# Edge network: destination keys from TensorE, as one-hots times a loaded block of 128 nodes, in place of gathers by GpSimd

## The edit

The four gathers of `q` per group, their index copies and one of the two `q` buffers are gone. SyncE loads, for each tile, 128 consecutive rows of `table1q` from an offset read from `dst_t` into `near`, and the group's `dst` values, repeated over all partitions, into `dst_row`. VectorE compares `dst_row` with `node_of` into one-hots `hot_t` (`turn_hot`); TensorE multiplies them with `near` into bank 7 (`expand`, two matmuls of 256 columns at a time, twice per group); ScalarE copies the bank to `q` in two halves (`take_q`). Bank 7 is now shared by `turn_x` and `expand`. The messages are written over `y`, so `msg` is gone too.

```diff
-        table1q = dram("table1q", (NP, H * D))
+        table1q = dram("table1q", (NP + WIN, H * D))
...
-        q = [view(G * H * D, [G, H * D]) for _ in range(2)]
+        q = view(G * H * D, [G, H * D])
+        near = [view(G * H * D, [G, H * D]) for _ in range(2)]
+        dst_row = view(G * P, [G, P], dt=I32)
+        hot_t = view(G * P, [G, P])
...
-        msg = [view(G * H * D, [G * H, D]) for _ in range(2)]
...
+            link(V.tensor_tensor(node_of[:, :], dst_t[:, :], rel[:, :], ALU.subtract))
+            link(V.tensor_scalar(node_of[:, :], node_of[:, :], part_f[:, 0:1], None, ALU.add))
...
-            def product(k, s):
-
-                z = s % 2
+            def product(g, k, s):
+
                 dve.wait_ge(kv_in[s], 64 * (k + 1))
                 dve.wait_ge(keys_in[s], 16 * (k + 1))
-                dve.wait_ge(q_in[z], 64 * (2 * k + s // 2 + 1))
+                dve.wait_ge(q_out, 2 * (g + 1))
                 V.tensor_tensor(halves(pair[s][:, :, D:PAIR]), halves(pair[s][:, :, D:PAIR]),
-                                q[z].unsqueeze(2).to_broadcast([P, G, 2, H * D]), ALU.mult).then_inc(products, 1)
+                                q.unsqueeze(2).to_broadcast([P, G, 2, H * D]), ALU.mult).then_inc(products, 1)
+
+            def turn_hot(g):
+
+                dve.wait_ge(row_in, 16 * (g + 1))
+                after(dve, q_done, 2 * g)
+                V.tensor_tensor(hot_t, dst_row, node_of[:, bass.ds(g * G, G)].unsqueeze(2).to_broadcast([P, G, P]),
+                                ALU.is_equal).then_inc(hot_turned, 1)
...
                     dve.wait_ge(y_affine, 2 * (i - 3))
-                    after(dve, sums1, 2 * (i - 5))
-                    V.scalar_tensor_tensor(msg[z], y[z], 0.01, y[z], ALU.mult, ALU.max).then_inc(msg_ready, 1)
+                    V.scalar_tensor_tensor(y[z], y[z], 0.01, y[z], ALU.mult, ALU.max).then_inc(msg_ready, 1)
...
                 if inside or i + 1 < NG:
-                    product(k + (s + 1) // U, (s + 1) % U)
+                    product(i + 1, k + (s + 1) // U, (s + 1) % U)
+                if inside or i + 2 < NG:
+                    turn_hot(i + 2)
                 if now[3]:
+                    after(dve, sums1, 2 * (i - 4))
                     V.tensor_tensor(y[odd], o_sb[odd], root[:, Q:2 * Q].unsqueeze(2).to_broadcast([P, Q, D]),
...
+            def take_q(g, j):
+
+                act.wait_ge(q_done, 2 * g + j + 1)
+                after(act, products, g)
+                A.activation(q[:, 2 * j:2 * j + 2, :].rearrange("p t n -> p (t n)"), psum[:, 7, :],
+                             ACT.Copy).then_inc(q_out, 1)
...
                     sigmoid(1)
                     norm(i - 1, (s + 3) % U, odd, 3)
+                if inside or i + 1 < NG:
+                    take_q(i + 1, 0)
+                if now[1]:
                     sigmoid(2)
                 if now[2]:
                     after(act, chain2, C2 * (i - 3))
                     take_o(0)
+                if inside or i + 1 < NG:
+                    take_q(i + 1, 1)
                 if now[1]:
                     sigmoid(3)
...
+            def expand(g, at_z, count, j):
+
+                pe.wait_ge(near_in[at_z], count)
+                pe.wait_ge(hot_turned, g + 1)
+                if j == 0:
+                    after(pe, xt_ready, g)
+                else:
+                    pe.wait_ge(q_out, 2 * g + 1)
+                for t in range(2):
+                    last = M.matmul(psum[:, 7, t * H * D:(t + 1) * H * D], hot_t[:, 2 * j + t, :],
+                                    near[at_z][:, 2 * j + t, :], start=True, stop=True)
+                last.then_inc(q_done, 1)
...
+                more = inside or i + 1 < NG
+                loaded = 64 * (2 * k + (s + 1) // 2 + 1)
 
                 def turn_x():
                     pe.wait_ge(kv_in[s], 64 * (k + 1))
-                    after(pe, xt_ready, i)
+                    pe.wait_ge(q_out, 2 * (i + 1))
...
                     turn(1)
                     m_u(1)
+                if more:
+                    expand(i + 1, odd, loaded, 0)
                 if now[2]:
                     o_pair(0)
                 if now[1]:
                     turn(2)
                     m_u(2)
+                if more:
+                    expand(i + 1, odd, loaded, 1)
                 if now[4]:
                     clear_sums()
                     sums(0)
...
             def sweep1(g, s, idx):
                 z = s % 2
-                after(pool, q_in[z], 64 * (g // 2) if isinstance(g, int) else (g - z) * 32)
-                K.tensor_copy(idx_dst[z][:, :], dst_t[:, bass.ds(g * G, G)]).then_inc(dst_ready, 1)
                 after(pool, normed, Q * (g - 3))
                 after(pool, xt_turned, g - 3)
                 gather(pair[s][:, :, 0:ROW1], table1, idx, kv_in[s])
-                pool.wait_ge(dst_ready, g + 1)
-                after(pool, products, g - 1)
-                gather(q[z], table1q, idx_dst[z], q_in[z])
                 if not isinstance(g, int) or g >= 5:
                     affine(g - 5, 1 - z)
...
+                    if s == 0:
+                        held[:] = bases(SPE, dst_t[0:1, bass.ds(g * G, U * G)])
+                    after(sp, q_done, 2 * (g - 1))
+                    for t in range(G):
+                        sp.dma_start(near[s % 2][:, t, :], table1q[bass.ds(held[G * s + t], WIN), :]
+                                     ).then_inc(near_in[s % 2], 16)
+                    after(sp, hot_turned, g)
+                    sp.dma_start(dst_row.rearrange("p t n -> p (t n)"),
+                                 dst_lin[:, bass.ds(g * G * P, G * P)].to_broadcast([P, G * P])).then_inc(row_in, 16)
```

More of the change, by code:

```diff
@@ L26 @@
 ACTE = mybir.EngineType.Activation
+SPE = mybir.EngineType.SP
 P = 128
@@ L129, in gnn @@
         idx_src = [sb(f"idx_src{s}", [P, G], I32) for s in range(2)]
-        idx_dst = [sb(f"idx_dst{s}", [P, G], I32) for s in range(2)]
         idx_blk = [sb(f"idx_blk{r}", [P, U * G], I32) for r in range(2)]
@@ L263, in gnn @@
         assert top[0] <= ARENA + NC * D, top[0]
-        offs = rel[0:1, :].bitcast(I32)
+        offs = dst_t[32:33, :]
+        node_of = rel
         psum = ctx.enter_context(nc.psum_tensor("psum", [P, 8, 512], F32))
@@ L330, in gnn @@
         idx_ready = sem("idx_ready1")
-        dst_ready = sem("dst_ready1")
         kv_in = [sem(f"kv_in{s}") for s in range(U)]
@@ L340, in gnn @@
         xn_in = sem("xn_in")
-        q_in = [sem(f"q_in{s}") for s in range(2)]
         ea_in = [sem(f"ea_in{s}") for s in range(U)]
         products = sem("products")
+        row_in = sem("dst_row_in")
+        near_in = [sem(f"near_in{z}") for z in range(2)]
+        hot_turned = sem("hot_turned")
+        q_done = sem("q_done")
+        q_out = sem("q_out")
         stats1 = sem("stats1")
@@ L786, in sweep1 @@
                     gate_m(3)
-            product(0, 0)
+            turn_hot(0)
+            product(0, 0, 0)
+            turn_hot(1)
             steps(dve, sweep1, NG, 8, 4, spare=U)
@@ L1025, in _ @@
             held = []
-            steps(act, sweep1, NG, 8, 4)
+            for j in range(2):
+                take_q(0, j)
+            steps(act, sweep1, NG, 8, 4, spare=U)
             for i in range(NBLK):
@@ L1221, in sums @@
                             last = M.matmul(psum[:, half, bass.ds(held[G * s + t], WIN)],
-                                            msg[z][:, t * H + 2 * half:t * H + 2 * half + 2, :].rearrange("p h d -> p (h d)"),
+                                            y[z][:, t * H + 2 * half:t * H + 2 * half + 2, :].rearrange("p h d -> p (h d)"),
                                             onehot[z][:, t, :], start=False, stop=t == G - 1)
@@ L1249, in _ @@
             held = []
-            steps(pe, sweep1, NG, 8, 4)
+            for j in range(2):
+                expand(0, 0, 64, j)
+            steps(pe, sweep1, NG, 8, 4, spare=U)
             pe.wait_ge(added1, 3 * NG)
@@ L1418, in put @@
                 pool.sem_inc(reused, 1)
-            pool.wait_ge(filled, 16 * 2 * NC)
+            pool.wait_ge(filled, 16 * (2 * NC + 1))
             steps(pool, put, R, SU, u=SU, spare=2)
@@ L1467, in _ @@
                     sp.dma_start(adj_rows[:, c, half * HALF:(half + 1) * HALF], zeros).then_inc(filled, 16)
+            sp.dma_start(table1q[NP:NP + WIN, :], zeros[:, 0:H * D]).then_inc(filled, 16)
             dve_done("deg")
@@ L1528, in _ @@
                              stage[b % 2]).then_inc(t1_out[b % 2], 16)
-                sp.dma_start(table1q.rearrange("(p c) d -> p c d", c=NC)[:, c, :],
+                sp.dma_start(table1q[0:NP, :].rearrange("(p c) d -> p c d", c=NC)[:, c, :],
                              stage[b % 2][:, :, D:ROW1]).then_inc(t1_out[b % 2], 16)
@@ L1550, in edges @@
                                  a["edge_t"][:, bass.ds(g * G * P, G * P)]).then_inc(ea_in[s], 16)
+                    if s == 0:
```

(3 more changed lines are left out.)

## The computation

```python
dst = dst[argsort(dst)]                                       # src likewise, in setup_inputs

def _L1_gnn_ref(x, edge_index, edge_feature, Kv2v, ...):      # N, D, H = 6250, 64, 4
    src, dst = (edge_index[0], edge_index[1])
    for h in range(H):
        K_v = x @ Kv2v[h]
        V_v = x @ Vv2v[h]
        K_E = edge_feature @ Ke2v[h]
        V_E = edge_feature @ Ve2v[h]
        q_i = K_v[dst]                                        # the destination keys
        alpha = concatenate([q_i * K_v[src], q_i * K_E], axis=1) * scale
        gate = sigmoid(_ln(alpha, ln_g[h], ln_b[h]))
        m = concatenate([V_v[src], V_E], axis=1)
        m = (m @ Wu[h] + bu[h]) * gate
        m = _leaky(_ln(m @ Wm[h] + bm[h], mln_g[h], mln_b[h]))
        heads.append(segment_sum(m, dst, num_segments=n))
```

## The kernel as it stood

| what | us |
|---|---|
| time, median of 3 runs | 13159.97 (13154.08 to 13163.57) |
| the profiled execution's own time | 13158.91 |
| its span | 13156.9 |

### Its profile

The page is one execution under the profiler, slowest core; times in us unless marked ns, Lnnn a source line. Parts: engine busy times, 40 slices in busy tenths (PEclk is TensorE's granted clock), DMA queues, the critical chain, the costliest instruction groups (busy, mean ns, idle before and its releaser), DMA issues.

```text
span 13156.9 us, 180797 instructions
## 1 busy us (share of the span) xinstructions
PE 9381.5 (71%) x45190; PEld 5936.4 (45%) x45191; DVE 8319.4 (63%) x18767; ACT 6293.3 (48%) x12680; POOL 8771.8 (67%) x6219
## 2 busy tenths in 40 slices
PE   1344444444475888888888888888888888669997
PEld 0233333333223555555555555555555565323322
DVE  3233333333206888888888888888878887237896
ACT  0111111111103777777777777777777777006442
POOL 1688888888703888888888888888888888000000
PEclk9999999999997899989899889888998988889997
DMA  9766666666693334333344333433343433669663
GB/s 413 238 158 151 151 151 151 153 152 153 160 416 120 119 121 121 119 120 120 119 121 121 120 120 120 121 119 121 120 120 120 120 119 108 245 275 359 230 218 124
DMA packets 1232640, 2147.28 MB, mean 163 GB/s; under 512 B 346081, under 2 KB 768306, under 8 KB 1218675
## 3 DMA queue, kind: packets, MB, share of 16 engines
q1 hardware_dynamic: 838120, 1657.69, 36.7%
q0 software_dynamic: 390240, 484.27, 16.7%
q10 hardware_dynamic: 4144, 3.51, 0.1%
HBM read 1652.11 MB, written 492.84 MB: 163 GB/s over the span
## 4 chain that ended last, share of the span: by engine, by line
POOL 42%; issue 20%; PE 16%; DMA 9%; DVE 4%; ACT 3%; SPq 3%; POOLq 1%; ACTq 0%; DVEq 0%; PEldq 0%
POOL arena L1376 22%; POOL adj L1415 13%; POOL arena L1428 6%; PE psum L1287 5%; DMA arena<-adj 4%; SPq L1467 3%; DMA adj<-put_val,put_idx 3%; PE psum L1332 2%; ACT arena L978 2%; PE psum L1206 1%; POOL arena L1431 1%; PE psum L1138 1%; PE psum L1299 1%; PE psum L1221 1%; PE psum L1195 1%
## 5 line engine op out<-in xcount | busy, mean ns | idle before, releaser
L1415 POOL DMA_INDIRECT adj<-put_val,put_idx x1616 | 2638.8, 1633 | 828.9 <-issue 461.7
L978 ACT ACTIVATE arena<-arena 128x128 f32<-128x128 f32 x6464 | 2664.0, 491 | 457.3 <-DVE arena L775 302.6
L1117 PE MATMUL psum<-ke,arena 64*128 64x256 f32 x3232 | 1451.6, 640 | 1867.7 <-DMA arena<-in_edge_t 1867.7
L1376 POOL DMA_INDIRECT arena<-table1q,idx_dst x1616 | 2259.2, 1398 | 492.3 <-issue 492.3
L1376 POOL DMA_INDIRECT arena<-table,idx_blk x1616 | 1850.7, 1145 | 431.9 <-issue 374.9
L1117 PEld LDWEIGHTS psum<-ke,arena 64*128 64x128 f32 x3232 | 1041.6, 330 | 2277.3 <-issue 2010.4
L954 ACT ACTIVATE arena<-psum 128x512 f32<-128x512 f32 x808 | 482.4, 597 | 2906.0 <-PE psum L1117 2906.0
L1195 PE MATMUL psum<-arena,wvu 128*128 128x512 f32 x3232 | 1852.9, 658 | 0.0
L1206 PE MATMUL psum<-wm,arena 128*128 128x64 f32 x12928 | 1800.0, 298 | 0.0
L1206 PEld LDWEIGHTS psum<-wm,arena 128*128 128x128 f32 x12928 | 1683.7, 210 | 213.2 <-issue 174.7
L984 ACT ACTIVATE arena<-psum,cols 128x512 f32<-128x512 f32 x1616 | 1253.3, 776 | 1081.1 <-PE psum L1187 1081.0
(11 more groups left out here) (214 smaller groups left out, 11788.6 us busy)
## 6 DMA issues: line engine op xcount, KB each, us to landing
arena<-adj SPq DMA_DIRECT2D x192, 1568.0 KB, 12.4
arena<-adj SPq DMA_DIRECT2D x336, 896.0 KB, 4.7
kept_keys<-arena SPq DMA_DIRECT2D x404, 512.0 KB, 4.2
arena<-kept_keys SPq DMA_DIRECT2D x404, 512.0 KB
adj<-arena SPq DMA_DIRECT2D x98, 1568.0 KB, 40.4
arena<-in_edge_t SPq DMA_DIRECT2D x808, 128.0 KB, 6.6
kept_hot<-arena SPq DMA_DIRECT2D x404, 256.0 KB, 3.5
arena<-kept_hot SPq DMA_DIRECT2D x404, 256.0 KB, 2.7
```

Of the source, the lines that this page charges most:

```text
L978: A.activation(to, at_, ACT.Identity, bias=shift[z][:, n:n + 1], scale=rstd[z][:, n:n + 1]).then_inc(normed, 1)
L1117: last = M.matmul(psum[:, 2 + 2 * z + j, t * H * D:(t + 1) * H * D], edge0[z][:, 2 * j + t, :], ke[D:P, :], start=True, stop=True)
L1376: K.indirect_dma_start(out=dst[:, t, :], out_offset=None, in_=table, in_offset=bass.IndirectOffsetOnAxis(ap=idx[:, t:t + 1], axis=0)).then ...
L1415: K.indirect_dma_start(out=adj, out_offset=bass.IndirectOffsetOnAxis(ap=put_idx[s][:, j:j + 1], axis=0), in_=put_val[s][:, j:j + 1], in_of ...
```

## A guess before measuring

TensorE was to become the limit: 14.5 us busy, 2.0 us of matmuls and a 1.4 us wait give 17.9 us per group, 17.0 with over half the clock dips gone; about 170 us saved, 12990 us (12720 to 13360).

## Timing with the edit

The kernel now needs 2.8% more time.

| kernel | us, median | ratio to before, 95% interval |
|---|---|---|
| before | 13160.69 (13151.18 to 13169.75, 8 runs) | |
| after | 13522.31 (13512.18 to 13533.82, 8 runs) | 1.0275 (1.0264 to 1.0286) |

A forecast was written before the change was run, and what follows sets the result against it.

The forecast's parts named there:

- GpSimd sets the pace, and its gathers are worth much: Edge network, GpSimd: busy 15.0 of 17.4 us per group; four gathers leaving take about 6.8 us off, to some 10.5.
- VectorE 0.6 us more, ScalarE 1.2 us more, neither the limit: Per edge group: the compare brings VectorE to 14.7 us, two copies bring ScalarE to 13.9 us; TensorE is the limit.
- Four matmuls of 256 columns, 2.0 us: TensorE's added work per edge group: four matmuls at half of 1.02 us each, on top of 14.5 us busy.
- Its wait of 1.4 us remains, the wait for the messages goes. That gives 17.9 us, or 16.4 us with none of the dips left: TensorE per edge group: wait before the second turn stays, message wait goes; 17.9 us at unchanged clock, 16.4 without dips.
- Something over half of the dips gone, 17.0 us: TensorE's clock in the edge network: over half the dips vanish, 17.0 us per group, 0.4 us times 404 groups saved.
- The 1.5 us per group that the forecast gave to all dips: Edge network, TensorE: dips between 2.4 and 1.2 GHz cost some 1.5 us per group before the change.
- all dips might stay: Strongest case against, TensorE's clock: dips stay whatever the waits do, 17.9 us per group, 13360 us; slower given 0.32.

## Looking back

### Why the prediction was wrong

The forecast was 12990 us (12720 to 13360), faster; measured were 13522 us, 2.75% slower than before.

The main cause of the slowdown is a wait that the forecast left out. The expansion is a pair of matmuls, done twice per group, that makes the destination keys out of one-hots and loaded rows. It writes bank 7 of PSUM, which also takes the turned `x`. TensorE comes to it 1.26 us before ScalarE has emptied it, since ScalarE does a norm of 1.64 us first. TensorE works its list in order, so everything behind stands still too. With only ScalarE's copy put ahead of that norm, the changed kernel took 12639 us; with only TensorE's expansion put behind the next block of matmuls, 12662 us. Either is faster than the old kernel by 3.8 to 4.0%, so the wait and what hangs on it cost 861 to 883 us, more than the whole loss of 362.

**GpSimd sets the pace, and its gathers are worth much: right.** With three of the four gathers of destination keys left out of the old kernel and nothing in their place it took 12095 us, 1074 us less. GpSimd's load fell to 477 us in 1000, or 8.7 us per group; with its issue gaps of 53 us in 1000 that is 9.7 us, where 10.5 were forecast. The rest is mostly the source gather, which took 1.00 us instead of 1.15, four times per group.

**VectorE 0.6 us more, ScalarE 1.2 us more, neither the limit: right.** The compare took 0.68 us and the two copies 0.60 us each. Doing three quarters of the compare again left the time at 13512 us. VectorE was busy for 14.5 us per group and ScalarE for 13.9; forecast were 14.7, which is 14.6 by the forecast's own terms, and 13.9. ScalarE's two copies were not tried alone, but with them ScalarE was busy for 853 us in 1000 in the kernel of 12639 us and for 760 in the slow one, so it had room there.

**"Four matmuls of 256 columns, 2.0 us": near.** The chain of waits shows 0.86 us for a pair at the full clock, so 1.7 us. With half of them left out a group at the full clock was 0.85 us shorter.

**"Its wait of 1.4 us remains, the wait for the messages goes. That gives 17.9 us, or 16.4 us with none of the dips left": this is the step that failed.** A dip is a stretch of TensorE at the lower clock, 1.2 GHz. Both waits did what was said (1.37 us stayed, the other is 0.0), but the list of waits ended there. The diff had the missing one in plain sight: the expansion waits for `xt_ready`, which ScalarE's copy of `x` signals, and in ScalarE's list that copy stands behind the first sigmoid and the second norm. With the wait a group takes 17.5 us at the full clock; without it, 16.14 us on the mean, near the 16.4 of the sum.

The left-out wait costs more than the 1.26 us that the trace shows as idle. With it the expansion starts 2.29 us after the product in front of it, and with the copy moved 0.86 us after it, before that product's recorded end: 1.43 us. It also takes 1.10 us instead of 1.03, together 1.5 us.

**"Something over half of the dips gone, 17.0 us": the size was near, but by luck.** Stretches at 1.2 GHz went from 20.5% to 7.5% of the time between 4700 and 10800 us, and the granted clock from 0.90 to 0.96. The 1.5 us per group that the forecast gave to all dips holds for TensorE's work: it was busy for 14.5 us per group before, and with the clock at 1.00 for 14.7 us, of which 1.7 are the expansion, so 13.0 without it. But the forecast had no reason for the dips that it left. The runs show one, the wait that it missed: filled with useless matmuls of 1.2 us the kernel took 13250 us, with no dip left from 4700 to 10800 us, and without the wait no group from 4700 us on had one. The forecast also gave slower by over 0.2% a chance of 0.32, on the ground that all dips might stay; that isn't how the kernel became slower.

So of the 883 us of the wait some 270 are clock and some 610 the standing still itself, 1.5 us per group. Added up per group, 16.14 us without the wait, 1.5 for the standing still and 0.7 for the dips give the 18.3 us that were measured.

What a dip costs hangs on the engine that sets the pace. Counted from one `affine` add of GpSimd to the next, groups of the old kernel with a dip took 17.55 us and those without 17.35 us, as GpSimd was the limit. In the new kernel, where TensorE's list of work and waits sets the pace, they took 20.3 us against 17.8 us.

The Trainium skill says in its page "TensorE: Matmul & The Clock Gate", Part 1: The HAM clock gate, that a monitor sets the clock to one of two levels by how busy the array has recently been. By that rule filling the wait restores the clock, and the traces agree: 0.96 before the filling, 1.00 after it.

The sum thus reads: 1074 us gained by leaving out three of the four gathers, some 544 us given back for the expansion, its compare, copies and loads, less what the fourth gather gains (12639 less 12095 us), and 883 us for the wait at bank 7. That makes 353 us, and measured were 362; beside the run without the gathers the old kernel took 13169 us, 8 more than in the table. What makes up the 544 us was not tried apart: the matmuls alone, at 1.7 us x 404, would cost 695 if TensorE had set the 14.76 us per group of the kernel without the three gathers, and VectorE was the busiest engine there. Nor was it tried to reorder ScalarE in the old kernel, where the trace shows no wait for that copy.

### What to carry to other kernels

When work moves to another engine, sum not only its duration but list every wait that it brings at its new place, and look up at which position the releaser stands in the other engine's list; a shared PSUM bank ties two lists together. If an idle gap of that kind appears, move one block on either side before judging the idea: here one such move turned 2.75% slower into 4% faster. Groups with a dip in TensorE's clock were 2.5 us longer than the others where TensorE set the pace, and 0.2 us where GpSimd did, so ask which engine is the limit before booking a dip as a saving.

### What the runs showed of the hardware

In the changed kernel two idle gaps of TensorE in a group of 17.5 us (1.37 us, in every fourth group 1.84, and 1.26 us) went with a granted clock of 0.96, and 0.93 where each expansion was also halved. With the second gap filled by matmuls, in groups as long, it was 1.00. With the first gap alone in a group of 16.1 us it was 1.00 too, and so it was with a single gap of 1.85 us in each group of 14.76 us, in the old kernel without three of its gathers. An experiment that takes work from TensorE can thus win less than the work: with two of the four matmuls gone the groups at the full clock were 0.85 us shorter, and the kernel gained 0.57 us per group.

A 2.28 us product over a width of 2048 on VectorE and 1.22 us steps over a width of 1024 kept their durations (2281 to 2283 ns, 1223 to 1216 ns) whether GpSimd was busy for 864 or 476 us in 1000.
